# Routed gate/up in chunks of 128 columns instead of 118, with gate's and up's remainders in one mixed chunk

## The diff under test

Gate and up are cut into columns of 128 with a remainder of 42 each. Units 0 to 2 hold two chunks of gate and two of up, as before but 128 wide. Unit 3 holds one of gate, one of up, and a mixed chunk of 106 columns: up's last 42 at PSUM rows 0 to 41 and gate's last 42 at rows 64 to 105. ScalarE and VectorE therefore do unit 3 in two instructions each. The product of the last down chunk has 42 rows, and the rest are zeros, set once, against zero rows of the down weights. The products are now kept for two tiles, the four units have banks 2 to 3, 4 to 5, 4 to 5 and 0 to 1, and all down matmuls of a tile stand together after unit 1 of the next tile, in bank 7.

```diff
-UNIT = 2 * CHUNK
+UNIT = 2 * P
+WHOLE = 2 * UNITS - 1
+LEFT = INNER - WHOLE * P
+GATE_AT = 64
+MIXED = GATE_AT + LEFT
+LOADED = (4 * UNIT, 4 * UNIT, 4 * UNIT, 2 * UNIT + 2 * P + MIXED)
...
-        hidden_unit = [sb(f"hidden_unit{u}", [CHUNK, 2 * TILE]) for u in range(UNITS)]
+        hidden_unit = [[sb(f"hidden_unit{n}_{u}", [P, 2 * TILE]) for u in range(UNITS)] for n in range(2)]
...
-        silu_unit = [sb(f"silu_unit{n}", [CHUNK, 2 * TILE]) for n in range(2)]
+        silu_unit = [sb(f"silu_unit{u}", [P, 2 * TILE]) for u in range(UNITS)]
...
-        down_experts = sb("down_experts", [CHUNK, EXPERTS * DOWN])
+        down_experts = sb("down_experts", [P, EXPERTS * DOWN])
...
-        unit_banks = ((bank[0], bank[1]), (bank[2], bank[3]))
-        y_banks = (bank[4], bank[5])
+        unit_banks = ((bank[2], bank[3]), (bank[4], bank[5]), (bank[4], bank[5]), (bank[0], bank[1]))
+        UNIT_FREED = (1 - UNITS, 3 - UNITS, 2, 0)
...
-                    sp.dma_start(w_units[n][:, u * 4 * UNIT:(u + 1) * 4 * UNIT].bitcast(F32),
-                                 split_units[bass.ds(expert * (UNITS * P) + u * P, P), :]).then_inc(s[f"unit_loaded{n}_{u}"], 16)
+                    sp.dma_start(w_units[n][:, u * 4 * UNIT:u * 4 * UNIT + LOADED[u]].bitcast(F32),
+                                 split_units[bass.ds(expert * (UNITS * P) + u * P, P), 0:LOADED[u]]).then_inc(s[f"unit_loaded{n}_{u}"], 16)
...
-                act.activation(silu_unit[u % 2][:], unit_banks[u % 2][0][0:CHUNK, :], ACT.Silu).then_inc(s["unit_silu"], 1)
+                gates = unit_banks[u][0]
+                if u < UNITS - 1:
+                    act.activation(silu_unit[u][:], gates[:], ACT.Silu).then_inc(s["unit_silu"], 1)
+                else:
+                    act.activation(silu_unit[u][:, 0:TILE], gates[:, 0:TILE], ACT.Silu)
+                    act.activation(silu_unit[u][0:LEFT, TILE:], gates[GATE_AT:MIXED, TILE:], ACT.Silu).then_inc(s["unit_silu"], 1)
...
-                dve.tensor_tensor(hidden_unit[u][:], unit_banks[u % 2][1][0:CHUNK, :], silu_unit[u % 2][:], ALU.mult)\
-                   .then_inc(s["unit_product"], 1)
+                gates, ups = unit_banks[u]
+                if u < UNITS - 1:
+                    dve.tensor_tensor(hidden_unit[n][u][:], ups[:], silu_unit[u][:], ALU.mult).then_inc(s["unit_product"], 1)
+                else:
+                    dve.tensor_tensor(hidden_unit[n][u][:, 0:TILE], ups[:, 0:TILE], silu_unit[u][:, 0:TILE], ALU.mult)
+                    dve.tensor_tensor(hidden_unit[n][u][0:LEFT, TILE:], gates[0:LEFT, TILE:], silu_unit[u][0:LEFT, TILE:],
+                                      ALU.mult).then_inc(s["unit_product"], 1)
...
+            for n in range(2):
+                dve.memset(hidden_unit[n][UNITS - 1][:, TILE:], 0.0).then_inc(s["zeroed"], 1)
+            dve.wait_ge(s["zeroed"], 2)
             rowsT_low(0, 0)
...
-                if not (isinstance(tile, int) and tile == 0 and u < 2):
-                    pe.wait_ge(s["unit_product"], UNITS * tile + (u - 1))
-                for half in range(2):
-                    for c in range(2):
-                        to = unit_banks[u % 2][half][0:CHUNK, c * TILE:(c + 1) * TILE]
-                        at = u * 4 * UNIT + half * UNIT + c * CHUNK
-                        high = w_units[n][:, at:at + CHUNK]
-                        low = w_units[n][:, at + 2 * UNIT:at + 2 * UNIT + CHUNK]
-                        mm(to, high, x_high[n][:], stop=False)
-                        mm(to, low, x_high[n][:], start=False, stop=False)
-                        last = mm(to, high, x_low[n][:], start=False)
+                if u == 2 or not (isinstance(tile, int) and tile == 0):
+                    pe.wait_ge(s["unit_product"], UNITS * tile + UNIT_FREED[u])
+                if u < UNITS - 1:
+                    chunks = [(half, c, half * UNIT + c * P, P) for half in range(2) for c in range(2)]
+                else:
+                    chunks = [(0, 0, 0, P), (1, 0, P, P), (0, 1, 2 * P, MIXED)]
+                for half, c, column, width in chunks:
+                    to = unit_banks[u][half][0:width, c * TILE:(c + 1) * TILE]
+                    at = u * 4 * UNIT + column
+                    high = w_units[n][:, at:at + width]
+                    low = w_units[n][:, at + 2 * UNIT:at + 2 * UNIT + width]
+                    mm(to, high, x_high[n][:], stop=False)
+                    mm(to, low, x_high[n][:], start=False, stop=False)
+                    last = mm(to, high, x_low[n][:], start=False)
                 last.then_inc(s["unit_done"], 1)
 
-            def down_unit(tile, n, u, expert):
-                pe.wait_ge(s["unit_product"], UNITS * tile + (u + 1))
-                if u == 0 and not (isinstance(tile, int) and tile == 0):
+            def down_of_tile(tile, n, expert):
+                pe.wait_ge(s["unit_product"], UNITS * tile + UNITS)
+                if not (isinstance(tile, int) and tile == 0):
                     pe.wait_ge(s["y_tile_read"], 2 * tile)
                 for half in range(2):
-                    for c in range(2):
-                        chunk = 2 * u + c
-                        last = mm(y_banks[half][:, 0:D],
-                                  hidden_unit[u][:, c * TILE + half * P:c * TILE + (half + 1) * P],
+                    for chunk in range(CHUNKS):
+                        last = mm(b_y[:, half * D:(half + 1) * D],
+                                  hidden_unit[n][chunk // 2][:, chunk % 2 * TILE + half * P:chunk % 2 * TILE + (half + 1) * P],
                                   down_experts[:, bass.ds(expert * DOWN + chunk * D, D)],
                                   start=chunk == 0, stop=chunk == CHUNKS - 1)
-                if u == UNITS - 1:
-                    last.then_inc(s["y_tile_done"], 1)
+                last.then_inc(s["y_tile_done"], 1)
...
                 unit_of(tile, n, 0, loads)
-                if not first:
-                    down_unit(tile - 1, 1 - n, 2, before)
                 unit_of(tile, n, 1, loads)
                 if not first:
-                    down_unit(tile - 1, 1 - n, 3, before)
+                    down_of_tile(tile - 1, 1 - n, before)
                 if not last:
                     rowsT(tile + 1, (j + AHEAD + 1) % SLOTS, k + ((j + AHEAD + 1) // SLOTS + 1))
                 unit_of(tile, n, 2, loads)
-                down_unit(tile, n, 0, expert)
                 unit_of(tile, n, 3, loads)
-                down_unit(tile, n, 1, expert)
```

More of the change, by code:

```diff
@@ L114, in build @@
         w_units = [sb(f"w_units{n}", [D, UNITS * 4 * UNIT], F32R) for n in range(2)]
-        hidden_unit = [sb(f"hidden_unit{u}", [CHUNK, 2 * TILE]) for u in range(UNITS)]
+        hidden_unit = [[sb(f"hidden_unit{n}_{u}", [P, 2 * TILE]) for u in range(UNITS)] for n in range(2)]
         x_high = [sb(f"x_high{n}", [D, TILE], F32R) for n in range(2)]
         x_low = [sb(f"x_low{n}", [D, TILE], F32R) for n in range(2)]
-        silu_unit = [sb(f"silu_unit{n}", [CHUNK, 2 * TILE]) for n in range(2)]
+        silu_unit = [sb(f"silu_unit{u}", [P, 2 * TILE]) for u in range(UNITS)]
         rows_in = [sb(f"rows_in{slot}", [P, 2, ROW]) for slot in range(SLOTS)]
         weighted = [[sb(f"weighted{n}_{half}", [P, D]) for half in range(2)] for n in range(2)]
-        sb("rest_of_raw", [P, SPLITS * 2 * UNIT - 2 * UNITS * 4 * UNIT - UNITS * 2 * TILE - 4 * TILE - 4 * TILE - SLOTS * 2 * ROW - 4 * D])
         split_out = sb("split_out", [D, 4 * UNIT], F32R)
         probs, probsT = sb("probs", [P, HEADS, KEYS]), sb("probsT", [KEYS, HEADS, P])
-        down_experts = sb("down_experts", [CHUNK, EXPERTS * DOWN])
+        down_experts = sb("down_experts", [P, EXPERTS * DOWN])
         x_in, ctx_in = sb("x_in", [P, D]), sb("ctx_in", [KEYS, D])
@@ L204, in build @@
             "stats2_done", "aggr2_done", "var2_done", "rstd2_done", "xn2_done", "rows_filled", "x1_kept_done", "xn2T_done",
-            "xnT_ready", "high_ready", "low_ready", "split_stored", "router_done", "raw_logits_out", "top_logit_done", "logits_ready", "exp_logits_done",
+            "xnT_ready", "high_ready", "low_ready", "split_stored", "zeroed", "router_done", "raw_logits_out", "top_logit_done", "logits_ready", "exp_logits_done",
             "route_step", "picked_ready", "weights_done", "rank_done", "rank_step", "rank_read", "rows_ready",
@@ L263, in load_expert @@
                   .then_inc(s["experts_loaded"], 16)
-                sp.dma_start(down_experts[:, bass.ds(e * DOWN, (CHUNKS - 1) * D)].rearrange("k (c d) -> k c d", d=D),
-                             t["down_experts"][bass.ds(e, 1), 0:whole, :].rearrange("e (c k) d -> k (e c) d", k=CHUNK))\
+                sp.dma_start(down_experts[:, bass.ds(e * DOWN, WHOLE * D)].rearrange("k (c d) -> k c d", d=D),
+                             t["down_experts"][bass.ds(e, 1), 0:WHOLE * P, :].rearrange("e (c k) d -> k (e c) d", k=P))\
                   .then_inc(s["experts_loaded"], 16)
```

(44 more changed lines are left out.)

## What the kernel has to compute

```python
D, E, TOPK, I = 128, 8, 2, 938

def _swiglu(x, gate_up, down):
    h = jnp.einsum('bsd,fd->bsf', x, gate_up)
    g, u = jnp.split(h, 2, axis=-1)
    return jnp.einsum('bsi,di->bsd', jax.nn.silu(g) * u, down)

def ffn(x, gate_weight, shared_gate_up, shared_down, experts_gate_up, experts_down):
    out = _swiglu(x, shared_gate_up, shared_down)
    probs = jax.nn.softmax(jnp.einsum('bsd,ed->bse', x, gate_weight), axis=-1)
    top_p, sel = jax.lax.top_k(probs, TOPK)
    top_p = top_p / (jnp.sum(top_p, axis=-1, keepdims=True) + 1e-08)
    cw = jnp.sum(top_p[..., None] * jax.nn.one_hot(sel, E, dtype=top_p.dtype), axis=2)
    for e in range(E):
        out = out + cw[..., e:e + 1] * _swiglu(x, experts_gate_up[e], experts_down[e])
    return out

x = x + xattn(layernorm(x), ctx_1024)
x = x + ffn(layernorm(x), ...)
```

## The kernel as it stood

| | |
|---|---|
| median of three runs | 1674.64 us (1671.82 to 1674.80) |
| the profiled execution's own time | 1668.17 us |
| its span | 1666.3 us |
| mean granted TensorE clock | 0.994 of full speed |
| TensorE matmul busy, whole span | 1546.8 us, 93% |
| weight load / VectorE / ScalarE / GpSimd busy | 81% / 63% / 55% / 37% |
| window 1200 to 1300 us (routed stage): TensorE, VectorE, ScalarE busy | 100.00, 37.63, 28.91 us |
| the same window: granted clock, DMA share, GB/s | 1.00, 0.76, 229 |
| silu of a unit / product of a unit, mean | 597 ns / 691 ns |
| split copy (ScalarE, 128x472), median, 32 of them | 588 ns |
| weight transfers of the routed stage | 284, 472.0 KB each, 4.9 us to landing |

### One profiled run, no edit

One profiled execution on the slowest core, in us unless ns is written; L12 is line 12 of the kernel. 1 busy time (PEld: TensorE's weight loads), 2 busy tenths in 40 slices (PEclk: granted clock), 3 DMA queues, 4 the chain that ended last, 5 costly groups with the idle time before them and its releaser, 6 DMA issues.

```text
span 1666.3 us, 44818 instructions
## 1 busy us (share of the span) xinstructions
PE 1546.8 (93%) x13246; PEld 1356.6 (81%) x13247; DVE 1048.8 (63%) x3396; ACT 923.1 (55%) x2053; POOL 612.2 (37%) x1077
## 2 busy tenths in 40 slices
PE   4898999999999999999999869999999999999998
PEld 3676767777777777777777769999999999999998
DVE  4877888888888888888888733343333433334333
ACT  3777777778777777777777722222222222222222
POOL 1333344444444444433333313333233332332333
PEclk9999999999999999999999989999999999999999
DMA  2234311111111111111000066877778777777785
GB/s 71 67 114 128 94 52 61 61 61 63 61 53 59 61 61 61 40 27 28 27 25 27 20 220 171 245 227 231 236 224 249 224 234 237 225 232 229 217 257 140
DMA packets 144597, 213.34 MB, mean 128 GB/s; under 512 B 15170, under 2 KB 101564, under 8 KB 144572
## 3 DMA queue, kind: packets, MB, share of 16 engines
q1 hardware_dynamic: 120028, 195.19, 35.4%
q0 software_dynamic: 24544, 17.84, 6.6%
HBM read 172.83 MB, written 40.15 MB: 128 GB/s over the span
## 4 chain that ended last, share of the span: by engine, by line
PE 65%; ACT 20%; issue 8%; DMA 4%; DVE 2%; POOL 0%; SPq 0%; POOLq 0%; DVEq 0%; ACTq 0%
PE bank L944 58%; ACT probsT L509 5%; ACT L556 4%; ACT L572 4%; DMA routed_rows<-row,rows 3%; ACT probs L504 3%; PE bank L972 2%; PE bank L987 2%; PE bank L1033 1%; PE bank L992 1%; ACT exp_logits L538 1%; PE bank L1139 1%; ACT hiddenT L497 1%; ACT xT L518 1%; ACT table_cue L572 1%
## 5 line engine op out<-in xcount | busy, mean ns | idle before, releaser
L898 DVE TENSOR_TENSOR hidden_unit<-bank,silu_unit 118x512 f32<-118x512 f32 x284 | 196.3, 691 | 418.2 <-ACT silu_unit L608 417.3
L944 PE MATMUL bank<-x_high,w_units 128*118 128x256 f32 x2272 | 440.1, 291 | 1.7 <-DMA w_units<-split_units 1.7
L608 ACT ACTIVATE silu_unit<-bank 118x512 f32<-118x512 f32 x284 | 169.5, 597 | 441.5 <-PE bank L944 441.5
L476 POOL DMA_INDIRECT out_rows<-weighted,rows_in x142 | 221.5, 1560 | 467.8 <-DMA out_rows<-weighted,rows_in 244.9
L944 PEld LDWEIGHTS bank<-x_high,w_units 128*118 128x118 f32 x2272 | 338.7, 181 | 2.1 <-DMA w_units<-split_units 2.1
L944 PE MATMUL bank<-x_low,w_units 128*118 128x256 f32 x1136 | 320.0, 282 | 0.0
L944 PE MATMUL bank<-down_experts,hidden_unit 118*128 x2272 | 299.4, 275 | 0.0
L944 PEld LDWEIGHTS bank<-down_experts,hidden_unit 118*128 118x128 f32 x2272 | 278.1, 191 | 0.0
L944 PE MATMUL bank<-up_shared,xnT 128*128 128x236 f32 x1024 | 251.4, 368 | 4.5 <-DVE hidden L768 4.3
L944 PEld LDWEIGHTS bank<-x_low,w_units 128*118 128x118 f32 x1136 | 204.4, 180 | 0.0
L944 PEld LDWEIGHTS bank<-up_shared,xnT 128*128 128x128 f32 x1024 | 178.0, 194 | 10.3 <-DVE hidden L768 5.3
(11 more groups left out here) (119 smaller groups left out, 2219.9 us busy)
## 6 DMA issues: line engine op xcount, KB each, us to landing
w_units<-split_units SPq DMA_DIRECT2D x284, 472.0 KB, 4.9
split_units<-split_out SPq DMA_DIRECT2D x32, 472.0 KB, 2.7
rows_in<-routed_rows SPq DMA_DIRECT2D x71, 130.0 KB, 2.2
raw_up<-in_up_units SPq DMA_DIRECT2D x8, 944.0 KB
x_in<-in_x SPq DMA_DIRECT2D x64, 64.0 KB
x_again<-in_x SPq DMA_DIRECT2D x64, 64.0 KB
out_rows<-out_tile SPq DMA_DIRECT2D x64, 64.0 KB
ctx_in<-in_ctx SPq DMA_DIRECT2D x64, 60.0 KB
```

The costliest lines, as they stand in the source:

```text
L476: pool.indirect_dma_start(out[:, :], bass.IndirectOffsetOnAxis(rows_in[slot][:, half, AT_TOKEN:].bitcast(I32), 0), weighted[n][half][:], N ...
L608: act.activation(silu_unit[u % 2][:], unit_banks[u % 2][0][0:CHUNK, :], ACT.Silu).then_inc(s["unit_silu"], 1)
L898: dve.tensor_tensor(hidden_unit[u][:], unit_banks[u % 2][1][0:CHUNK, :], silu_unit[u % 2][:], ALU.mult)\
L944: return pe.matmul(o_, l_, r_, start=start, stop=stop)
```

## A guess before measuring

The prediction took TensorE to bound the routed stage: 1674.6 us, less 25.2 for fewer gate/up matmuls, plus 3 for small terms, gave 1652 us, 8 times in 10 between 1645 and 1660.

## On the chip

Run time stayed within half a per cent, up by 0.41%.

The changed kernel takes 1679.40 us (median of 20 runs, 1674.08 to 1683.40) against 1672.30 us before (20 runs, 1668.96 to 1677.62): ratio 1.0041, 95% interval 1.0033 to 1.0050. It is 7 us slower. The profiled execution has a span of 1677.0 us, 10.7 us more than the one before.

The account below looks back on a forecast made before the run.

Parts of the forecast that it names:

- TensorE is the bound: Routed stage: TensorE's gate/up matmuls idle only 1.7 us in all, so stage time is 71 tiles times its queue's pitch.
- Three matmuls fewer, 0.355 us a tile: Routed stage, TensorE: 48 gate/up matmuls a tile become 45, saving 0.355 us a tile, 71 times, 25.2 us.
- wider weights should cost nothing: TensorE gate/up matmuls: 128 weight columns instead of 118 add no time, since down records already load 128 at no longer pitch.
- The strongest way to the other side: Gate/up matmul pitch follows weight width, 0.118 us becoming 0.128: 5.7 us more, 1683 us; slower by over 0.2% given 0.05.
- With the DMA engines 76% busy and whole tiles of lead I expect no wait: Routed stage's weight loads: growing from 1.89 to 2.02 MB a tile makes nothing wait.
- The small terms: TensorE waits some 1.5 us after the last tile; first-stage split copies and two memsets add 1 to 2 us together.

## Looking back

### Why the prediction was wrong

**The main cause.** The prediction took TensorE alone as the limit of the routed stage. It was at 9.47 us a tile, but a second loop ran right beside it: GpSimd's two scatter-adds of a tile wait for those of the tile before, and SyncE's queue loads rows, and the weights behind them, only when older adds have landed. Before the change 40 of its 70 turns already waited for an add, while the mean turn, 9.42 us, still kept up with TensorE. Shortening TensorE's tile to 9.16 us uncovered that loop: 62 turns waited for an add, they took 9.54 us on average, and the mean tile took 9.51 us. It shows in one pair of runs: with one of the two adds of a tile left out, the changed kernel takes 1649.66 us, 1.24% less than the kernel before on the same chip, with all tiles at 9.16 us; the kernel before without that add takes 1670.94 us, no different from its 1669.17 us.

**"TensorE is the bound", so that the stage is 71 times the pitch of its queue: true of the kernel before, not of the changed one.** The prediction counted TensorE's idle time, 1.7 us, and the silus and products, which end early. It did not look at the adds or at what the weight loads wait for.

**Three matmuls fewer, 0.355 us a tile: right, less a small share.** An undisturbed tile went from 9.47 to 9.16 us, 0.31 us less, or 22 us in 71 tiles in place of 25.2. The missing 3 us are the term "wider weights should cost nothing": three matmuls with 128 columns of weights take 0.36 us against about 0.355 with 118. The Trainium skill, TensorE: Matmul & The Clock Gate, section LDWEIGHTS (loading the stationary operand), says that a weight load's time goes with its columns and not with its rows. The traces agree: 181 ns for 118 columns of 128 rows, 191 ns for 128 columns of 118 rows, 192 ns for 128 by 128. But loads overlap matmuls here, and nearly none of it reaches the pitch. The predicted 1652 us is close to the 1649.66 us of the kernel with half of its adds: the sum was of the right size for a kernel without the second loop.

**The strongest way to the other side, a pitch that follows the width of the weights: wrong as well.** It would have been 0.128 us a matmul; it is 0.120. Its 1683 us lies within 4 us of the measured 1679.40 us by coincidence: the slower time came from elsewhere.

**"With the DMA engines 76% busy and whole tiles of lead I expect no wait" for the added weight bytes: the step that failed.** The lead of weights counts from the moment the queue reaches them, and in that queue they stand behind the load of a tile's rows, which waits for the adds. At 1309.91 us of the trace after, the landing of an add has released the row load, and four weight loads follow from 1311.14 us on. The first two are for units that TensorE wants from 1316.3 us on, 5 us later, and the third is for the next tile's first unit, for which TensorE then waits until 1319.61 us. At that unit the tiles lose nearly all of the 23.6 us that waits take: its weights land 0.22 us before their use in the median tile, against 3.49 us before the change and 3.06 us with half of the adds.

The added bytes did count, through the adds. They were fewer than the prediction said, 1.93 to 2.02 MB or 4.5% (its 1.89 MB divides 1888 KB by 1000). With loads of 1.93 MB a tile again, the changed kernel takes 1657.38 us (before: 1669.17), its turns that wait for an add 9.30 us and its mean tile 9.29 us, and the 67 tiles lose 9.0 us in place of 23.6. So 4.5% more bytes, put at nothing, cost some 15 us in the tiles of the profiled executions, more than half of what TensorE had gained; the other 9 us are lost to the adds even with the old bytes.

**The small terms.** From the last tile's transposes to the end the changed kernel takes 26.1 us against 24.1, near the 1.5 us of the prediction. The first transposes start 5.1 us later in the profiled execution. They start at 980.5 to 982.7 us in the four variants of the changed kernel that were run, and at 980.7 to 983.1 us in the kernel before and its two variants. So the 5.1 us are probably that one execution's own and no part of the 7 us, though the changed kernel itself was profiled only once.

**Slower, not only level.** Mean tile 9.51 us against 9.47 is 2.6 us in 67 tiles, the end 2.0 us, the first three tiles 1 us. Part of that may be the bytes: the kernel before, loading 2.02 MB a tile to another pitch, takes 0.23% more.

**What stays open.** Why a turn of adds takes 9.5 us, and not less. It isn't set by bytes and the number of adds alone: with the row loads put behind the weight loads, the turns that wait for an add take 10.16 us and the kernel 1723.00 us; with ScalarE issuing the weights, 9.47 us and 1668.31 us. A burst of four weight loads that begins when an add ends would fit, as the second add of a tile lands after it. But with ScalarE issuing the weights the loads were only partly spread over the tile, and those turns still took 9.47 us, so this is not shown. Nor is it settled what part the down matmuls' move into one block has: it was not tried alone.

### What to carry to other kernels

When one engine is busy 100% of a stage, look for the loop with the next shortest period before summing what a faster engine brings: here the page before the change said of GpSimd that 244.9 us of its idle time ended with its own DMA. In 40 of 70 turns the add before, and not TensorE, released the next one, so the adds had hardly any time to spare at 9.47 us a tile. The room for a gain is the distance to that loop. Whether the loop is the limit is tested cheaply by halving its work in both kernels, old and new, though that does not give its shortest period: a turn got longer or shorter with the weight bytes and with the order of a queue. A transfer's lead is counted from the last wait ahead of it in its queue, and not from the time when its own buffer is free.

### What the runs showed that I had not expected

- The length of a read-and-add scatter depends on what shares the DMA engines: its landing took from 3.2 to 8.3 us in one execution, and 4.3% fewer weight bytes shortened a turn that waits for an add by 0.24 us. In the changed kernel the DMA engines are a third busy and full in alternation, and the turn of the adds goes in step with that (DMA share and GB/s are the last two columns of these windows):

```profile
1300.00:1303.00 3.00, 2.05 (x2) 1.00 0.30 64
1303.00:1306.00 3.00, 1.07 (x1) 1.00 1.01 282
1306.00:1309.00 3.00, 0.00 (x0) 1.00 1.05 348
1309.00:1312.00 3.00, 1.77 (x2) 1.00 0.36 117
1312.00:1315.00 3.00, 1.34 (x1) 1.00 1.00 274
1315.00:1318.00 3.00, 0.00 (x0) 1.00 1.08 331
```

- A mean DMA share of 0.76 hid that: there was no room in the six microseconds in which the second add had to land. The kernel before alternates too, with shares of 1.07, 0.39, 1.04, 1.09, 0.34 and 0.85 in the same windows, so the bursts did not come with the change.
- Moving the load of a tile's rows behind two weight loads in a queue, with all bytes kept, made the changed kernel take 1723.00 us in place of 1679.40 (3.2% and 0.4% more than the kernel before).
